# Ten of 64 Toeplitz convolutions written as three float32r products, with fillers and moved steps at the front

## The chip, the cores and the metric

The kernel runs on one core of one Trainium2 chip. The metric is the device time of one execution in microseconds. A core has TensorE (PE, matrix products; its weight loads are listed apart as PEld), VectorE (DVE), ScalarE (ACT), GpSimd (POOL) and the queue engine SyncE (SP), which issues most of the DMAs. Each engine works through its own list of instructions in order and waits on semaphores that other engines raise.

## The reference, cut to what matters

```python
def reference(x, fside_S2_0, ctx_2048, g_xattn, g_ffn, L0_xattn_k, L0_ffn_Wr, L0_ffn_We, L0_ffn_be):
    x = x + tanh(g_xattn) * xattn(layernorm(x), k, bias=fside_S2_0, x1=ctx, x2=ctx, num_heads=8)
    x = x + tanh(g_ffn)   * ffn(layernorm(x), Wr, We, be)
    return x
# x, ctx: (16, 128, 256); k: (16, 256); We: (8, 256, 256)
# xattn: kv[b,h,i,j,l] = v[b,h,i,l] * x2[b,h,j,l]          (h: 16 heads, i and j: 8 each)
#        y  = causal convolution of kv along l with k[h]   (length 256) + kv * bias[h,i]
#        out[b,h,j,l] = sum over i of y[b,h,i,j,l] * x1[b,h,i,l]
# ffn:   logits = x @ Wr, the top 2 of 8 experts, softmax of the two as gates,
#        out = sum over e of gate_e * (x @ We[e] + be[e])
```

All of it is float32.

## The kernel before, in words

**Tiles.** The work is cut into 16 tiles of 128 rows, two tiles to a group g, so 8 groups. A group has 8 convolution steps ("heads" in the code, n = 8g + h, 64 in all). Step n forms the products kv (128 by 512) of one v block and one context block, multiplies them on PE with a Toeplitz matrix of the filter k (the two halves of the 256 positions: one product with 512 columns and one with 256), and DVE weighs the result Y by the context into z_sb. After four steps DVE sums them (`reduce`, L828) into mixT. PE transposes mixT, DVE adds it to x (`residual`), ACT and DVE normalise it, PE transposes it (`transpose_xn`), ACT rounds it to float32r (xnT_hi) and DVE takes the rest (xnT_lo, `rest_xn`, L858).

**Units.** A group has 8 units of two experts. A unit is six float32r products of 512 columns on PE (L702 to L704: hi by hi, hi by lo, lo by hi, for two halves of the contraction). Even units are gated and added on DVE (`add`, L905 and L908), odd ones are scaled by their gate on ACT (`weigh_unit`, L586) into a ring `ge` of GES = 8 tiles and summed on GpSimd (`add_gated`, L448 and L452).

**Slots.** The order of every engine is written out by hand over 84 slots. Slot n holds convolution n (up to 63), and unit k stands in slot 20 + k, so from slot 20 to 63 each slot has one convolution and one unit. The other steps have a slot in the table of AT_ constants: (12,) means slot 8g + 12; a pair such as (-6, 3) means 8g - 6, with slot 3 for group 1. All engines go by slot numbers, but GpSimd takes `add_gated` seven slots late (POOL_LEAD), so it runs several slots ahead of PE: its product kv for slot n may be made as soon as the ring of KVS = 8 kv tiles has room. Within a slot each engine takes the steps in the order in which its loop lists them.

**Gates.** PE's `route` (slot 8g + 19) gives the logits, DVE's `top_two` picks two, ACT's `logistic` gives their weights, and GpSimd's `gates` (its slot 8g + 25, for group 0 slot 24) writes the gates which DVE's `add` of the unit in slot 8g + 20 needs. `round_gates` (ACT, 8g + 21) and `gates_rest` (GpSimd, 8g + 26) split the gates for the transposition and the product with the expert biases, `expert_bias`; ACT's `keep_bias` (8g + 24, L573) copies the result into the sum to which GpSimd adds.

**Skip term.** DVE's `biased` (8g - 2), GpSimd's `products` (8g + 3), DVE's `skip_sum` (8g + 3) and GpSimd's `skip_term` (8g + 7 and 8g + 10) give the part kv * bias.

**Banks.** Y has three PSUM banks, so convolution n waits for the weighing of n - 3. M has two banks for units, so unit k waits for the addition of unit k - 2. T has two banks for the transpositions in turn, so `transpose_xn` of group 0 waits until DVE's `biased` (L799) of group 2 has read its bank.

**Front.** PE begins with 16 transpositions of the identity (WARM_UP, L745) and, after the two first transpositions of v, four more (WARM_MORE, L749). ACT rounds the expert weights in slots 5 to 12 and writes their negative; two accumulating DMAs that GpSimd issues in slots 15 and 21 (WE_REST, L475) turn it into the rest we_lo.

The convolution before:

```python
pe.matmul(y, toep[:, n % H, 0:P], m, start=True, stop=False)
pe.matmul(y[:, lower:], toep[:, n % H, P:L], m[:, 0:lower], start=False, stop=True).then_inc(y_s, 1)
```

Each of these float32 products appears in the profile as two instructions (L681: 128 for 64 products; L682 likewise).

## Time and profile before

| | |
|---|---|
| Median of 3 runs | 218.32 us (218.24 to 219.41) |
| Profiled execution, its own time | 215.51 us |
| Its span in the profile | 213.7 us |
| Busy: PE, DVE, POOL, ACT | 95%, 80%, 71%, 54% of the span |
| Share of PE in the chain that ended last | 81% |
| Matrix instructions, as many weight loads | 836 |
| Mean granted TensorE clock | 0.992 |

The profiled execution is one run; its own time is the span and 1.8 us around it. A busy share is the time in which the engine had an instruction under way; matmuls overlap, so a duration of one is longer than the distance to the next. The distance is read best in the chain of waits, which counts from end to end. The granted clock is 1.00 at TensorE's full 2.4 GHz and 0.50 at 1.2 GHz.

### The profile page before, as it was taken

Reading aid. Unit: us, or ns where it says so; the run is one execution under the profiler, and the core shown is the slowest. Engines: PE = TensorE matmul, PEld = TensorE weight load, DVE = VectorE, ACT = ScalarE, POOL = GpSimd, SP = SyncE. Lnnn points to the kernel's source line nnn. Section 1 sums busy time; section 2 is a strip of 40 time slices with the busy share of each in tenths; the row PEclk is TensorE's granted clock in tenths of the full one; section 3 lists DMA queues with packets and bytes.
Section 4 is the critical chain, followed back from the end, with each engine's and each line's share of the span. In section 5 each row is a group of like instructions: output and inputs, shape, how many; then the busy total and the mean of one; then the engine's idle time right before and its main releaser. Section 6 shows DMA issues by size and latency. Waiting matters only on the chain.

```text
span 213.7 us, 3055 instructions
## 1 busy us (share of the span) xinstructions
PE 203.6 (95%) x836; PEld 144.7 (68%) x836; DVE 171.0 (80%) x345; ACT 116.2 (54%) x274; POOL 151.2 (71%) x199
## 2 busy tenths in 40 slices
PE   6899795999999999999999999999999999999993
PEld 6555352677677766787668766777677767878872
DVE  3479899989987899589996899689995899755444
ACT  3647998258633685527643676426323643785520
POOL 2798969958477975979766975979776543747653
PEclk9999999699999999999999999999999999999999
DMA  5899929090000000000000000000000000000001
GB/s 159 240 376 380 390 76 173 15 184 2 0 3 25 0 25 0 3 26 2 25 0 25 3 26 0 0 25 2 28 0 25 2 28 0 25 23 3 29 25 49
DMA packets 8513, 12.91 MB, mean 60 GB/s; under 512 B 1280, under 2 KB 5808, under 8 KB 8496
## 3 DMA queue, kind: packets, MB, share of 16 engines
q1 hardware_dynamic: 7952, 10.61, 14.6%
q0 software_dynamic: 544, 2.10, 5.6%
q8 instruction: 7, 0.11, 0.2%
q14 instruction: 10, 0.08, 0.1%
HBM read 8.51 MB, written 2.10 MB: 50 GB/s over the span
## 4 chain that ended last, share of the span: by engine, by line
PE 81%; DVE 6%; DMA 5%; SPq 4%; issue 2%; ACT 2%; DVEq 0%
PE Y L681 19%; PE M L702 12%; PE M L704 11%; PE M L703 11%; PE Y L682 10%; DMA x_sb<-in_x 5%; PE T L658 4%; PE R L727 3%; PE Y L702 3%; PE Y L704 3%; PE Y L703 3%; DVE mixT L828 2%; DVE z_sb L818 2%; PE R L740 2%; SPq L333 1%
## 5 line engine op out<-in xcount | busy, mean ns | idle before, releaser
L315 POOL TENSOR_TENSOR kv<-vT,cT 128x512 f32<-128x512 f32 x63 | 67.7, 1102 | 5.3 <-DVE vT L918 4.7
L681 PE MATMUL Y<-kv,toep 128*128 128x512 f32 x128 | 67.4, 609 | 0.1
L448 POOL TENSOR_TENSOR we_f<-we_f,ge 128x256 f32<-128x256 f32 x60 | 44.1, 736 | 22.8 <-ACT we_f L573 18.1
L818 DVE TENSOR_TENSOR z_sb<-Y,cT 128x512 f32<-128x512 f32 x64 | 43.4, 683 | 13.1 <-PE Y L682 13.1
L702 PE MATMUL M<-we_hi,xnT_hi 128*128 128x512 f32 x104 | 47.1, 453 | 0.0
L682 PEld LDWEIGHTS Y<-kv,toep 128*128 128x128 f32 x128 | 24.8, 194 | 31.8 <-issue 31.8
L704 PE MATMUL M<-we_hi,xnT_lo 128*128 128x512 f32 x104 | 41.1, 395 | 0.0
L703 PE MATMUL M<-we_lo,xnT_hi 128*128 128x512 f32 x104 | 40.9, 393 | 0.0
L828 DVE TENSOR_REDUCE mixT<-z_sb 128x256 f32<-128x2304 f32 x16 | 40.7, 2541 | 0.0
L682 PE MATMUL Y<-kv,toep 128*128 128x256 f32 x128 | 38.6, 384 | 0.0
L586 ACT ACTIVATE ge<-M,gate 128x256 f32<-128x256 f32 x52 | 21.6, 467 | 27.8 <-issue 14.2
L681 PEld LDWEIGHTS Y<-kv,toep 128*128 128x128 f32 x128 | 24.2, 195 | 5.0 <-POOL kv L315 0.4
L702 PEld LDWEIGHTS M<-we_hi,xnT_hi 128*128 128x128 f32 x104 | 19.7, 189 | 5.3 <-issue 1.7
L704 PEld LDWEIGHTS M<-we_hi,xnT_lo 128*128 128x128 f32 x104 | 19.6, 188 | 4.5
L703 PEld LDWEIGHTS M<-we_lo,xnT_hi 128*128 128x128 f32 x104 | 19.7, 190 | 2.9
L408 POOL TENSOR_TENSOR z_sb<-u_sb,cT 128x256 f32<-128x256 f32 x16 | 11.0, 686 | 10.4 <-DVE u_sb L807 10.4
L398 POOL TENSOR_TENSOR w_sb<-vbT,cT 128x512 f32<-128x512 f32 x8 | 10.2, 1276 | 8.6 <-DVE vbT L799 8.6
L545 ACT ACTIVATE tdiff<-diff 128x2 f32<-128x2 f32 x8 | 1.6, 204 | 25.5 <-DVE diff L875 25.5
L905 DVE SCALAR_TENSOR_TENSOR we_f<-M,gate,we_f 128x256 f32<-128x256 f32 x14 | 6.7, 479 | 10.2 <-PE M L704 7.4
L908 DVE SCALAR_TENSOR_TENSOR we_f<-M,gate,we_f 128x256 f32<-128x256 f32 x26 | 12.6, 484 | 0.9
L515 ACT ACTIVATE v_sb<-x_sb,shift,rstd 128x256 f32<-128x256 f32 x15 | 8.2, 593 | 8.1 <-DVE shift L785 8.1
L452 POOL TENSOR_TENSOR we_f<-we_f 128x256 f32<-128x256 f32 x15 | 11.0, 733 | 2.2
(94 smaller groups left out, 301.2 us busy)
## 6 DMA issues: line engine op xcount, KB each, us to landing
cT<-in_ctxt SPq DMA_DIRECT2D x8, 256.0 KB, 7.1
we_f<-in_we SPq DMA_DIRECT2D x4, 512.0 KB, 9.5
we_lo<-we_f POOLq DMA_DIRECT2D x2, 1024.0 KB, 9.1
out<-we_f SPq DMA_DIRECT2D x16, 128.0 KB, 1.7
toep<-in_toep SPq DMA_DIRECT2D x3, 512.0 KB, 9.0
x_sb<-in_x SPq DMA_DIRECT2D x3, 512.0 KB, 8.0
toep<-in_toep SPq DMA_DIRECT2D x2, 256.0 KB, 4.7
x_sb<-in_x SPq DMA_DIRECT2D x2, 128.0 KB, 2.2
```

The source lines that it names most:

```text
L315: return eng.tensor_tensor(kv[:, (HG * g + h) % KVS], vi, cj, ALU.mult)
L408: pool.tensor_tensor(z_sb[:, tile % 2, :, :, :, J], u, cj, ALU.mult).then_inc(ninth_s, 1)
L448: pool.tensor_tensor(acc2[:, a], acc2[:, a], ge[:, n % GES], ALU.add).then_inc(sum_s, 1)
L586: act.activation(ge[:, n % GES], m[:, e % 2], ACT.Copy, scale=gate[:, g % 2, t, e:e + 1]).then_inc(gated_s, 1)
L681: pe.matmul(y, toep[:, n % H, 0:P], m, start=True, stop=False)
L682: pe.matmul(y[:, lower:], toep[:, n % H, P:L], m[:, 0:lower], start=False, stop=True).then_inc(y_s, 1)
L702: pe.matmul(o, xnT_hi[:, g % 2, t, n], we_hi[:, n, e:e + 2], start=(n == 0), stop=False)
L703: pe.matmul(o, xnT_hi[:, g % 2, t, n], we_lo[:, n, e:e + 2], start=False, stop=False)
L704: last = pe.matmul(o, xnT_lo[:, g % 2, t, n], we_hi[:, n, e:e + 2], start=False, stop=(n == LB - 1))
L818: dve.tensor_tensor(z_sb[:, tile % 2, q, :, :, 0:J], Y[n % Y_BANKS][:].rearrange("p n (j i) -> p n j i", i=J), ci.broadcast_to([P, NB, J, ...
L828: dve.tensor_reduce(mixT[:, g % 2, t].rearrange("p n h j -> p h n j"), z_sb[:, tile % 2], op=ALU.add, axis=mybir.AxisListType.X).then_inc( ...
L908: dve.scalar_tensor_tensor(out=acc[:, a], in0=m[:, 1], scalar=gate[:, g % 2, t, e + 1:e + 2], in1=acc[:, a], op0=ALU.mult, op1=ALU.add).th ...
```

## The change: what it does

- **Convolutions 26, 30, 34, ... 62** (ten, those of heads 2, 6, 10 and 14 from slot 24 on) are computed as float32r: toep and kv are each split into a rounded part and the rest, and three products (hi by hi, hi by lo, lo by hi) of 512 and three of 256 columns stand in place of one float32 product of each width.
- ACT rounds four toep blocks of 128x256 (slots 17 to 20) and ten kv tiles of 128x512 (three slots ahead of the convolution). GpSimd forms four rests of toep (slots 22 to 25) and ten rests of kv (in slot n + 1, behind the kv product of that slot).
- The ring `ge` goes from 8 to 6 tiles.
- PE's fillers: 14 instead of 16 at the start, six behind each of the two first transpositions of v instead of four behind both, and eight new ones ahead of the wait of `transpose_xn` of group 0.
- Steps get other slots: `biased` 8g - 3, `skip_sum` 8g + 2 (first one in slot 1), `normalise1` 8g + 14, `round_xn` 8g + 17 (behind `keep_bias`), `gates` 8g + 23 and `gates_rest` 8g + 24 on GpSimd (first ones 23 and 25), the two accumulating DMAs in slots 14 and 16, the rest of wr in 18 and that of the expert biases in 21. The statistics of group 1 go from slot 1 to slot 0.

```diff
--- before.py
+++ after.py
@@ -59,12 +59,16 @@
-GES = 8
+GES = 6
...
-WARM_UP, WARM_MORE = 16, 4
+SPLIT_HEADS = (2, 6, 10, 14)
+SPLIT_FROM = 24
+SPLIT_RING = 2
+ADD_TOEP, ADD_TOEP_REST, ADD_KV, ADD_KV_REST = 17, 22, 3, 1
+WARM_UP, WARM_MORE, WARM_XN = 14, (6, 6), 8
@@ -73,15 +77,16 @@
-AT_STATS, AT_ROOT, AT_SCALES, AT_NORM = ((-10, 1), (-10, 1)), (-10, 1), (-9, 1), (-8, 1)
-AT_V, AT_BIASED, AT_SKIP, AT_SKIP_SUM = (-6, 3), (-2, 4), (3, 8), (3, 10)
-AT_MIX, AT_RESIDUAL, AT_ROOT1, AT_SCALES1, AT_NORM1 = (12,), ((12,), (12,)), (13,), (13,), (15,)
-AT_XN, AT_ROUND, AT_REST = (16,), (16,), (16,)
+AT_STATS, AT_ROOT, AT_SCALES, AT_NORM = ((-10, 0), (-10, 0)), (-10, 0), (-9, 1), (-8, 0)
+AT_V, AT_BIASED, AT_SKIP, AT_SKIP_SUM = (-6, 3), (-3, 4), (3, 8), (2, 10)
+AT_MIX, AT_RESIDUAL, AT_ROOT1, AT_SCALES1, AT_NORM1 = (12,), ((12,), (12,)), (13,), (13,), (14,)
+AT_XN, AT_ROUND, AT_REST = (16,), (17,), (16,)
...
-POOL_GATES, POOL_GATES_REST, FIRST_GATES = (25,), (26,), 24
+POOL_GATES, POOL_GATES_REST, FIRST_GATES = (23,), (24,), 23
...
-FIRST_SKIP, FIRST_SUM, POOL_LEAD, LAST_LEAD = 2, 2, 7, 2
-AT_TANH, AT_GAINS, WE_ROUND, WE_REST, OTHER_REST = 1, 3, 5, (15, 21), 17
+FIRST_SKIP, FIRST_SUM, POOL_LEAD, LAST_LEAD = 2, 1, 7, 2
+ADD_BE_REST = 21
+AT_TANH, AT_GAINS, WE_ROUND, WE_REST, OTHER_REST = 1, 3, 5, (14, 16), 18
@@ -102,6 +107,11 @@
+def split_index(n):
+    return SPLIT.index(n) if n in SPLIT else None
@@ -130,6 +140,7 @@
+SPLIT = [n for n in range(SPLIT_FROM, HEADS) if n % H in SPLIT_HEADS]
@@ -167,6 +178,10 @@
+        toep_hi = sb("toep_hi", [P, len(SPLIT_HEADS), L], F32R)
+        toep_lo = sb("toep_lo", [P, len(SPLIT_HEADS), L], F32R)
+        kv_hi = sb("kv_hi", [P, SPLIT_RING, NB * PAIR], F32R)
+        kv_lo = sb("kv_lo", [P, SPLIT_RING, NB * PAIR], F32R)
@@ -257,6 +272,7 @@
+        toep_hi_s, toep_lo_s, kv_hi_s, kv_lo_s = sem("toep_hi_ready"), sem("toep_lo_ready"), sem("kv_hi_ready"), sem("kv_lo_ready")
@@ -313,6 +329,10 @@
+        def kv_row(n):
+            return kv[:, n % KVS].rearrange("p n i j -> p (n i j)")
@@ -390,6 +410,20 @@
+            def toep_rest(k):
+                pool.wait_ge(toep_hi_s, k + 1)
+                pool.tensor_tensor(toep_lo[:, k], toep[:, SPLIT_HEADS[k]], toep_hi[:, k].bitcast(F32), ALU.subtract).then_inc(toep_lo_s, 1)
+            def kv_rest(n):
+                f = split_index(n)
+                pool.wait_ge(kv_hi_s, f + 1)
+                pool.wait_ge(kv_s, n)
+                if f >= SPLIT_RING:
+                    pool.wait_ge(y_s, SPLIT[f - SPLIT_RING] + 1)
+                pool.tensor_tensor(kv_lo[:, f % SPLIT_RING], kv_row(n), kv_hi[:, f % SPLIT_RING].bitcast(F32), ALU.subtract).then_inc(kv_lo_s, 1)
@@ -456,6 +490,10 @@
+                if slot - ADD_KV_REST in SPLIT:
+                    kv_rest(slot - ADD_KV_REST)
+                if 0 <= slot - ADD_TOEP_REST < len(SPLIT_HEADS):
+                    toep_rest(slot - ADD_TOEP_REST)
@@ -476,6 +514,7 @@
+                if slot == ADD_BE_REST:
@@ -585,6 +624,19 @@
+            def round_toep(k):
+                h = SPLIT_HEADS[k]
+                act.wait_ge(toep_s[max(m for m in range(5) if (0, 2, 4, 8, 12)[m] <= h)], 16)
+                act.activation(toep_hi[:, k], toep[:, h], ACT.Copy).then_inc(toep_hi_s, 1)
+            def round_kv(n):
+                f = split_index(n)
+                act.wait_ge(kv_s, n)
+                if f >= SPLIT_RING:
+                    act.wait_ge(y_s, SPLIT[f - SPLIT_RING] + 1)
+                act.activation(kv_hi[:, f % SPLIT_RING], kv_row(n), ACT.Copy).then_inc(kv_hi_s, 1)
@@ -592,6 +644,10 @@
+                if slot + ADD_KV in SPLIT:
+                    round_kv(slot + ADD_KV)
+                if 0 <= slot - ADD_TOEP < len(SPLIT_HEADS):
+                    round_toep(slot - ADD_TOEP)
@@ -676,8 +732,20 @@
-                m = kv[:, n % KVS].rearrange("p n i j -> p (n i j)")
+                m = kv_row(n)
...
+                if n in SPLIT:
+                    f, k = split_index(n), SPLIT_HEADS.index(n % H)
+                    pe.wait_ge(toep_lo_s, k + 1)
+                    pe.wait_ge(kv_lo_s, f + 1)
+                    hi, lo = kv_hi[:, f % SPLIT_RING], kv_lo[:, f % SPLIT_RING]
+                    terms = [(toep_hi[:, k], hi), (toep_hi[:, k], lo), (toep_lo[:, k], hi)]
+                    for t, (w, o) in enumerate(terms):
+                        pe.matmul(y, w[:, 0:P], o, start=(t == 0), stop=False)
+                    for t, (w, o) in enumerate(terms):
+                        last = pe.matmul(y[:, lower:], w[:, P:L], o[:, 0:lower], start=False, stop=(t == len(terms) - 1))
+                    last.then_inc(y_s, 1)
+                    return
@@ -711,6 +779,9 @@
+                if g == 0:
+                    for _n in range(WARM_XN):
+                        pe.transpose(M[0][:, 0, 0:P], ident[:], ident[:])
@@ -745,8 +816,8 @@
-            for _n in range(WARM_MORE):
-                pe.transpose(M[0][:, 0, 0:P], ident[:], ident[:])
+                for _n in range(WARM_MORE[t]):
+                    pe.transpose(M[0][:, 0, 0:P], ident[:], ident[:])
...
```

## Rows read from the trace of the kernel before

**Rows 1.** The page's busy times by engine.
```profile
PE 203.6 (95%) x836; PEld 144.7 (68%) x836; DVE 171.0 (80%) x345; ACT 116.2 (54%) x274; POOL 151.2 (71%) x199
```

**Rows 2.** One group's period: stretch, busy PE, PEld, DVE, ACT, POOL, clock, DMA, GB/s.
```profile
56.50:80.90 24.40, 24.40 (x103) 17.42 (x102) 21.21 (x42) 13.52 (x34) 18.67 (x25) 1.00 0.03 11
```

**Rows 3.** The chain in order of time, slot 40 onwards: start us, us, what.
```profile
105.03 0.86 PE Y L681 x2
105.89 0.43 PE Y L682 x2
106.32 0.44 PE T L658 x4
...
108.08 0.23 PE M L702
```

**Rows 4.** Timeline of PE, products of 16 columns in `route`: start, duration, what.
```profile
91.45 0.26 PE L727 MATMUL R<-wr_parts,xnT_hi 128*128 128x16 f32 x1
91.56 0.26 PE L727 MATMUL R<-wr_parts,xnT_lo 128*128 128x16 f32 x1
```

**Rows 5.** Groups of instructions by line and shape: busy us, mean ns, idle before.
```profile
L315 POOL TENSOR_TENSOR kv<-vT,cT 128x512 f32<-128x512 f32 x63 | 67.7, 1102 | 5.3 <-DVE vT L918 4.7 <-ACT vT L522 0.5
...
L448 POOL TENSOR_TENSOR we_f<-we_f,ge 128x256 f32<-128x256 f32 x60 | 44.1, 736 | 22.8 <-ACT we_f L573 18.1
...
L398 POOL TENSOR_TENSOR w_sb<-vbT,cT 128x512 f32<-128x512 f32 x8 | 10.2, 1276 | 8.6 <-DVE vbT L799 8.6
...
L630 ACT ACTIVATE we_hi<-we_f 128x512 fp32r<-128x512 f32 x8 | 4.9, 616 | 0.0
```

**Rows 6.** Line 785 on DVE: duration ns min/median/max, first and last start.
```profile
L785 DVE SCALAR_TENSOR_TENSOR shift<-mv,rstd x9: 159/783/915, 4.2 to 130.2; 128x2 f32<-128x2 f32 x7, 128x1 f32<-128x1 f32 x2
```

**Rows 7.** Timeline of PE at the front, 25 to 38 us.
```profile
25.98 0.66 PE L658 MATMUL T<-ident,v_sb 128*128 128x128 f32 x4 [1.35 <-ACT v_sb L515]
...
34.35 0.59 PE L682 MATMUL Y<-kv,toep 128*128 128x256 f32 x2
...
37.50 0.87 PE L658 MATMUL T<-ident,xn 128*128 128x128 f32 x3 [2.56 <-DVE vbT L799]
```

**Rows 8.** Busy time and granted clock behind that wait, columns as in rows 2.
```profile
37.50:38.50 1.00, 1.00 (x5) 1.00 (x6) 0.97 (x3) 0.00 (x0) 1.00 (x1) 0.50 0.06 16
```

**Rows 9.** The chain in order of time at the front.
```profile
9.37 9.68 DMA x_sb<-in_x
...
37.50 1.09 PE T L658 x4
38.59 1.71 PE Y L681 x2
40.30 0.78 PE Y L682 x2
...
44.09 0.79 PE R L727 x8
...
51.66 0.43 PE Y L682 x2
```

**Rows 10.** Timeline of DVE behind the front.
```profile
41.70 0.67 DVE L858 TENSOR_TENSOR xnT_lo<-T,xnT_hi 128x512 fp32r<-128x512 f32 x1
...
44.13 0.69 DVE L818 TENSOR_TENSOR z_sb<-Y,cT 128x512 f32<-128x512 f32 x1 [0.56 <-PE Y L682]
...
50.48 0.48 DVE L908 SCALAR_TENSOR_TENSOR we_f<-M,gate,we_f 128x256 f32<-128x256 f32 x1
```

**Rows 11.** Timelines of DVE, PE, POOL and DVE where additions meet units and gates.
```profile
110.70 0.48 DVE L908 SCALAR_TENSOR_TENSOR we_f<-M,gate,we_f 128x256 f32<-128x256 f32 x1
...
112.94 0.48 PE L702 MATMUL M<-we_hi,xnT_hi 128*128 128x512 f32 x1
...
121.86 0.22 POOL L420 TENSOR_TENSOR gate<-gk 128x16 f32<-128x16 f32 x1
...
122.29 0.48 DVE L905 SCALAR_TENSOR_TENSOR we_f<-M,gate,x 128x256 f32<-128x256 f32 x1
```

## The prediction

> **What bounds the kernel now.** I read the page's busy times first: TensorE is busy for 95% of the span [rows 1]. A busy share alone proves little, since its durations overlap. The chain of waits comes next: in order of time it is one PE step after another [rows 3], 81% of it by the table above. Cut by groups, a period of eight slots lasts 24.40 us, with PE busy in all of it, DVE in 21.2, GpSimd in 18.7 and ACT in 13.5 [rows 2]. From slot 17 to the end PE never stands, so every microsecond taken off PE there moves the end, as long as DVE and GpSimd keep up. The same chain gives PE's true distances: a convolution is 0.86 + 0.43 = 1.29 us, four transpositions 0.44, one float32r product of 512 columns 0.23 [rows 3]. The front is different. PE stands for 2.56 us before the transpositions of xn, waiting for DVE's vbT [rows 7], and what follows runs at half clock, 0.50 granted against 1.00 in the steady period [rows 8, 2].
>
> **The split convolutions.** One replaces 1.29 us by three products of 512 and three of 256 columns. The first are priced by the units' product, which has the same form: 3 x 0.23 = 0.69. No float32r product of 256 columns is in the trace. From below: products of 16 columns with a full weight load each follow each other every 0.11 us [rows 4], so no product with its own load is cheaper. From above: it cannot cost more than one of 512, 0.23. The float32 passes scale with their columns (0.86 for two of 512, 0.43 for two of 256), so half of 0.23, 0.12, is nearest; I take 0.12. The convolution becomes 0.69 + 0.36 = 1.05, a gain of 0.24, and ten give 2.4 us. With 0.11 they give 2.7; with 0.23 they cost 0.9.
>
> The page "TensorE: Matmul & The Clock Gate" of the Trainium skill, section "Back-to-back issue gap", has a product at full clock take its columns at 2.4 GHz and 2.5 ns, which is 216 ns for 512 and 109 ns for 256. The trace does not agree for 512 (0.23), so its 256 may be low as well; by it a split convolution would take an estimated 0.97 us and ten would gain 3.2.
>
> **What feeds them.** ACT rounds a 128x512 tile in 0.62 us [rows 5], ten times, and four half-sized ones: under 8 us on an engine with 10.9 us idle in every period [rows 2]. The rounding stands three slots (8 us) ahead of PE, so it is off the path. GpSimd's rest of kv reads two contiguous tiles of 512 like w_sb, 1.28 us; the cheaper neighbour is kv with 1.07 to 1.10 [rows 5], and from above I keep twice the dearer row, 2.6, because the operand is one that ACT has just written. I take 1.28. Two in a period make 18.7 + 2.6 = 21.3 us of a period that shrinks to 24.4 - 0.5 = 23.9. The cover is GpSimd's lead and its idle time, 5.7 us a period now [rows 2]. Behind `kv_rest(n)` in its queue stand the products kv from n + 2 on, the skip term and the gates. The first kv rest waits for ACT, which reaches slot n - 3 about when GpSimd is in slot n + 1; this costs some of its lead and not PE's time. The four toep rests (half of 1.28 each, 2.6 us in all, slots 22 to 25) fall before the gated additions begin to fill the engine, and the two extra waits on PE are met long before. Cost: 0. If that cover were gone, each late microsecond would be PE's.
>
> **The gates.** This is the tightest place: the gate is ready at 122.08 and DVE uses it at 122.29 [rows 11], so 2.6 us more on GpSimd would be late by 2.4. Moving `gates` two slots forward takes it past two kv products and one pair of additions, 2 x 1.10 + 2 x 0.74 = 3.7 us [rows 5], more than the 2.6 added. It then waits for ACT's weights about as now. `gates_rest`, also two slots forward, will stand a microsecond for `round_gates`, which takes GpSimd's free time from 2.6 to about 1.5 us a period. `skip_sum`, `biased` and `keep_bias`, each earlier in its queue, shorten waits of GpSimd, which stands before its additions for `keep_bias` and before `products` for `biased` [rows 5]. `round_xn` behind `keep_bias` comes 0.6 us later, but DVE is still in its 2.5 us sum then. Ring GES of six: an odd unit needs the additions of the unit six slots before, and GpSimd has done these. The two accumulating DMAs and the small rests only change places in GpSimd's queue at the front, where the kv products are slots ahead of PE; the second DMA goes five slots forward, past kv products of 1.10 each [rows 5], and can only land sooner for unit 2, while GpSimd at worst stands a microsecond more for ACT's last rounding. All zero for PE.
>
> **The front.** ACT waits until 19.05 for x, a transfer of 9.68 us [rows 9], and DVE behind it works nearly without a gap; so whatever the 14, 6 and 6 fillers do to the first convolutions (0.4 us less at the start, 0.4 more before the first, perhaps an earlier full clock) is absorbed: 0. Moving the statistics of group 1 to slot 0 leaves ACT's order as it is: 0. `biased` in slot 13 goes ahead of one weighing, so vbT is there 0.6 us sooner; then xn is the last that PE waits for, and it is ready just before 37.5 as well, so I count nothing (at most 0.15). The eight fillers are the main edit. The last convolution before ends at 34.94 [rows 7]; eight transpositions at 0.11 (0.44 for four, [rows 3]) last until 35.8 and leave 1.7 us idle in place of 2.56. A wait of 1.35 at 25.98 left the clock up: four transpositions took 0.66 there, while three took 0.87 after 2.56 [rows 7]. 1.7 is a little nearer to the first, so I take the clock as kept. Then the transpositions and convolution 17 take 0.44 + 1.29 = 1.73 instead of 1.09 + 1.71 + 0.78 = 3.58 [rows 9], which is 1.85 less.
>
> What is late next: `route` needs xnT_lo, which DVE, with no gap before it, finishes at 42.35 [rows 10]. PE reached route at 44.09 [rows 9], so 1.74 is all that passes. The second limit is unit 2, which needs DVE's addition ended at 50.96 [rows 10]. PE was there at 52.09 [rows 9]; with 1.74 less it arrives at 50.35. DVE will have moved up by the 0.56 us in which it waited for convolution 19 [rows 10], to 50.4. Both let 1.7 through. I take 1.7 for the front, bounds 0 (the clock falls) and 1.9. In the periods behind, DVE ends an addition at 111.18 that PE needs at 112.94 [rows 11], 1.8 us of room; 0.5 of it goes to the shorter period.
>
> **Sum.** 2.4 + 1.7 = 4.1 us. The profiled execution took 215.51 us (span 213.7 and 1.8 around it) and would take 211.4. The median of the runs, 218.32, is 2.8 us above it; the profile does not say where these lie, so I subtract the same 4.1: **214.2 us**.
>
> **Rivals.**
> *The clock falls anyway.* For it: 1.7 us idle is more than the 1.35 that was harmless. Only the 2.4 of the split convolutions remain: 218.3 - 2.4 = 215.9.
> *The 256-column product costs as much as one of 512* because six weight loads stand where four stood. For it: a load is busy for 144.7 / 836 = 0.17 us [rows 1]; against: 16-column products every 0.11 [rows 4]. Then 218.3 + 0.9 - 1.7 = 217.5.
> *DVE is held up by GpSimd.* DVE's small operation of L785 takes 0.16 at its shortest and 0.78 in the median [rows 6]; the long ones lie beside GpSimd's tensor operations. There are three such a period. If GpSimd's 14% more work adds 0.5 to each, DVE gives up 1.5 of its 1.3 us of room, 0.2 in each of five periods, and at the front, where DVE limits, 1.0: 218.3 - 4.1 + 2.0 = 216.2.
> The Trainium skill's "GPSIMD Engine Reference", section "Specifications", states that GpSimd shares its SBUF interfaces with VectorE, against instructions in a 2-port mode or with two SBUF inputs. By that rule the move of work to GpSimd speaks against this change; the long median of L785 agrees with it.
> *GpSimd becomes the bound (slower).* Its place is `kv_rest` in slots 27, 31, ...; it decides from 2.6 us each, where 18.7 + 5.2 reaches the period of 23.9. At 3.8 us each, GpSimd needs 26.3, is 2.4 late in each of five periods, 12 in all; some 5 are covered by its lead, 7 reach PE through late gates and kv rests: 218.3 - 4.1 + 7 = 221.2. Against: no row of this size takes over 1.3 us [rows 5].
>
> **Numbers.** Forecast 0.61, with a range of its own of 213.2 to 215.2 (0.11 to 0.15 for the product, front 1.4 to 1.9); clock falls 0.12; DVE held up 0.11; dear 256 columns 0.06; GpSimd bound 0.06; and 0.04 that the 2.8 us between profile and median shift by themselves. A change within 0.5% (217.2 to 219.4) can hardly be told from none. Faster 0.80: the forecast, the clock, most of the DVE case and a little of the rest; same 0.12; slower 0.08. Range: 212.3 to 217.3, from ten convolutions at 0.11 with a median nearer to its profile, up to the dear product.
>
> **What would show it.** PE's chain: 0.23 and about 0.12 in the ten convolutions, 1.05 each; no clock of 0.50 behind slot 16; route at about 42.4; PE without idle from then on; GpSimd busy some 21.3 us a period; gates ready before DVE's first addition. It is wrong if PE waits for kv_lo or for an addition in the steady part, if the half clock is still there, or if the 256-column products lie 0.15 us apart or more.

## The result, and what the profile after shows

The changed kernel takes 213.0 us (median of 20 runs, 211.84 to 214.52). The kernel before took 218.14 us beside it (20 runs, 213.43 to 219.41). The runs of before lie in clusters, 3 at 213.4 to 213.8, 4 at 215.1 to 215.8 and 13 at 218.0 to 219.4; the changed kernel has no high cluster. The ratio, 0.9911 with a 95% interval of [0.9882, 0.994] and so some 1.9 us, leaves the 13 late runs of before out. The profiled executions lie 2.6 us apart: 215.51 us before, 212.88 after (span 213.7 and 211.1). So three numbers need an explanation: 2.6 us in the profiles where 4.1 was forecast, a median that fell by 5.1, and 213.0 where 214.2 was forecast.

The page of the changed kernel, busy times and GpSimd's new group (answers to [rows 1, 5]):
```profile
PE 201.8 (96%) x870; PEld 146.8 (70%) x870; DVE 167.2 (79%) x345; ACT 123.0 (58%) x288; POOL 166.4 (79%) x213
...
L425 POOL TENSOR_TENSOR kv_lo<-kv,kv_hi 128x512 fp32r<-128x512 f32 x10 | 12.9, 1286 | 1.7 <-ACT kv_hi L638 1.7
```
GpSimd took on 15.2 us of work (151.2 to 166.4), 34 more matmuls run in 1.8 us less busy time, and the rest of kv costs 1.286 us each, the 1.28 that was taken.

The chain in order of time, one split convolution (answers to [rows 3]):
```profile
62.58 0.69 PE Y L744 x3
63.28 0.35 PE Y L746 x3
```
Three products of 512 columns and three of 256: 1.04 us where the float32 form takes 0.86 + 0.43. Ten of them give 10 x 0.25 = 2.5 us, which is nearly the whole 2.6.

The chain at the front (answers to [rows 9]):
```profile
22.85 2.35 issue
25.20 0.68 DVE z_sb L889
...
29.08 2.05 PE Y L749 x2
31.13 0.56 PE Y L750 x2
...
39.03 0.66 PE T L714 x4
39.69 0.86 PE Y L749 x2
40.55 0.43 PE Y L750 x2
...
44.00 0.79 PE R L798 x8
44.79 0.96 PE Y L749 x2
```
Two places are to be compared. Behind the transpositions of xn the clock now stays up: 0.66 + 0.86 + 0.43 = 1.95 us instead of 1.09 + 1.71 + 0.78 = 3.58, and that saves 1.63. But they start at 39.03 instead of 37.50, 1.53 later. What is left is 0.1: the convolution behind `route` starts at 44.79 instead of 44.09 + 0.79 = 44.88. And the half clock has not gone, it has moved: two passes of 512 columns take 2.05 at 29.08.

TensorE's timeline names the new gap, in the changed kernel:
```profile
26.46 0.66 PE L714 MATMUL T<-ident,v_sb 128*128 128x128 f32 x4 [2.75 <-ACT v_sb L554]
...
29.08 2.05 PE L749 MATMUL Y<-kv,toep 128*128 128x512 f32 x2 [0.23 <-DVE z_sb L889]
...
37.12 1.04 PE L784 MATMUL M<-ident 128*128 128x128 f32 x8
39.03 0.66 PE L714 MATMUL T<-ident,xn 128*128 128x128 f32 x4 [0.88 <-ACT xn L574]
```
At the same place TensorE stood 1.35 before [rows 7]; now it stands 2.75 for v. The last two lines are the eight fillers, which do what they were put there for: 0.88 idle instead of 2.56. The clock in both stretches (columns: busy us of PE, PEld, DVE, ACT, POOL; granted clock; DMA; GB/s; answers to [rows 8]) and in a period (answers to [rows 2]):
```profile
28.40:29.40 1.00, 0.77 (x3) 0.35 (x2) 1.00 (x2) 1.00 (x4) 1.00 (x2) 0.50 0.00 0
37.00:40.00 3.00, 2.12 (x16) 1.57 (x15) 2.93 (x9) 1.98 (x6) 2.28 (x3) 1.00 1.03 184
77.00:101.00 24.00, 24.00 (x109) 17.83 (x108) 20.48 (x42) 14.70 (x37) 21.27 (x27) 1.00 0.04 12
```

Who makes v late? "issue" in the chain means that the engine waited for nothing that the profile shows. The timeline of VectorE in the changed kernel puts it into one small instruction:
```profile
22.51 0.17 DVE L854 RECIPROCAL rstd<-sd 128x2 f32<-128x2 f32 x1 [1.17 <-ACT sd L541]
22.71 2.57 DVE L856 SCALAR_TENSOR_TENSOR shift<-mv,rstd 128x2 f32<-128x2 f32 x1
25.20 0.68 DVE L889 TENSOR_TENSOR z_sb<-Y,cT 128x512 f32<-128x512 f32 x1
```
`shift`, two elements per partition, takes 2.57 us and ends at 25.28. GpSimd's timeline beside it, the changed kernel:
```profile
21.12 4.14 POOL L331 TENSOR_TENSOR kv<-vT,cT 128x512 f32<-128x512 f32 x4
28.09 1.35 POOL L513 DMA_DIRECT2D we_lo<-we_f  x1 [2.83 <-ACT we_lo L687]
```
Its unbroken run of products ends at 21.12 + 4.14 = 25.26. In the profiled execution of before the same instruction got through sooner, in the midst of such a run (first VectorE, then GpSimd, both before):
```profile
23.10 0.92 DVE L785 SCALAR_TENSOR_TENSOR shift<-mv,rstd 128x2 f32<-128x2 f32 x1
```
```profile
21.90 5.17 POOL L315 TENSOR_TENSOR kv<-vT,cT 128x512 f32<-128x512 f32 x5
```
Five products in 5.17 us put a border between two of them near 21.90 + 2 x 1.03 = 23.97 (an estimate); it ended at 24.02. So this instruction, which the change does not touch, seems either to slip in at a border or to stand until the run ends.

How much of that reaches v depends on when x, a DMA's load, is there. ACT's first reading of it, before and then after:
```profile
19.08 0.42 ACT L494 ACTIVATE copied<-x_sb 128x256 f32<-128x256 f32 x1 [1.46 <-DMA x_sb<-in_x]
```
```profile
18.69 0.42 ACT L533 ACTIVATE copied<-x_sb 128x256 f32<-128x256 f32 x1 [1.99 <-DMA x_sb<-in_x]
```
From there to the transpositions of v it is 6.90 us before and 7.77 after, so the stall costs 0.87. The seventeen traces of this study agree: 6.89 to 6.91 us in the twelve in which `shift` took up to 1.03 us or was rewritten, and 7.52 to 8.73 in the five in which it took 2.32 to 3.53. But x itself is there at anything from 18.25 to 20.11; why is open. Single profiled executions can therefore differ by some tenths of a us for this reason alone; where it matters below, the time is given.

But the stall explains only a part of the gap. TensorE resumed at 26.46 instead of 25.98, 0.48 later, and idled 1.40 longer; the other 0.92 is that it arrived earlier, at 26.46 - 2.75 = 23.71 instead of 24.63. Why, its first convolution shows. Before, then after, timelines of TensorE:
```profile
8.15 1.92 PE L681 MATMUL Y<-kv,toep 128*128 128x512 f32 x2
9.86 0.74 PE L682 MATMUL Y<-kv,toep 128*128 128x256 f32 x2
```
```profile
8.03 1.02 PE L749 MATMUL Y<-kv,toep 128*128 128x512 f32 x2
8.89 0.59 PE L750 MATMUL Y<-kv,toep 128*128 128x256 f32 x2
```
Two passes of 512 columns take 2.05 us where 0.50 is granted and 1.02 where 1.00 is, so before began at about half speed and the changed kernel at full speed. This is read from the durations alone: the profile's column of the granted clock stands at 1.00 over the first 11 us in both, and so the start does not count in the mean clock either. With the new fillers TensorE comes sooner to a wait whose data come no sooner.

### The profile page after: what moved, and what is told of

The parts are those of the page before. It is cut to its first block, busy times and chain, and to the rows that moved or that the text cites. A ratio compares the mean times of both kernels' runs of the same rounds, so it can differ in the third digit from the quotient of the medians.

```text
span 211.1 us, 3180 instructions
## 1 busy us (share of the span) xinstructions
PE 201.8 (96%) x870; PEld 146.8 (70%) x870; DVE 167.2 (79%) x345; ACT 123.0 (58%) x288; POOL 166.4 (79%) x213
## 4 chain that ended last, share of the span: by engine, by line
PE 81%; DMA 4%; SPq 4%; DVE 3%; ACT 3%; issue 3%; DVEq 0%; ACTq 0%
PE Y L749 16%; PE M L770 12%; PE M L772 11%; PE M L771 11%; PE Y L750 8%; DMA x_sb<-in_x 4%; PE T L714 4%; PE Y L744 3%; PE R L798 3%; PE Y L770 3%; PE Y L772 3%; PE Y L771 3%; PE Y L746 2%; PE R L811 2%; SPq L353 1%
## 5 line engine op out<-in xcount | busy, mean ns | idle before, releaser
L331 POOL TENSOR_TENSOR kv<-vT,cT 128x512 f32<-128x512 f32 x63 | 68.6, 1109 | 4.8 <-DVE vT L989 4.8
L749 PE MATMUL Y<-kv,toep 128*128 128x512 f32 x108 | 56.4, 603 | 0.3 <-DVE z_sb L889 0.2
L770 PE MATMUL M<-we_hi,xnT_hi 128*128 128x512 f32 x104 | 45.9, 441 | 0.0
L750 PEld LDWEIGHTS Y<-kv,toep 128*128 128x128 f32 x108 | 20.8, 193 | 26.5 <-issue 26.5
L750 PE MATMUL Y<-kv,toep 128*128 128x256 f32 x108 | 32.7, 385 | 0.0
L749 PEld LDWEIGHTS Y<-kv,toep 128*128 128x128 f32 x108 | 19.9, 192 | 4.7 <-issue 0.9
L425 POOL TENSOR_TENSOR kv_lo<-kv,kv_hi 128x512 fp32r<-128x512 f32 x10 | 12.9, 1286 | 1.7 <-ACT kv_hi L638 1.7
L486 POOL TENSOR_TENSOR we_f<-we_f 128x256 f32<-128x256 f32 x15 | 10.9, 728 | 2.1
L574 ACT ACTIVATE xn<-x,shift,rstd 128x256 f32<-128x256 f32 x16 | 8.7, 592 | 5.5 <-DVE shift L923 5.4
L442 POOL TENSOR_TENSOR z_sb<-u_sb,cT 128x256 f32<-128x256 f32 x16 | 11.8, 736 | 0.0
```

The costliest lines, as they stand in the source:

```text
L331: return eng.tensor_tensor(kv[:, (HG * g + h) % KVS], vi, cj, ALU.mult)
L425: pool.tensor_tensor(kv_lo[:, f % SPLIT_RING], kv_row(n), kv_hi[:, f % SPLIT_RING].bitcast(F32), ALU.subtract).then_inc(kv_lo_s, 1)
L770: pe.matmul(o, xnT_hi[:, g % 2, t, n], we_hi[:, n, e:e + 2], start=(n == 0), stop=False)
```

## The experiments

None of the kernels leaves work out. Each ran beside the kernel before. The changed kernel did not run again beside them, so a comparison with its 213.0, or of two variants of different sessions, is weaker than the ratios. Theory A: the split is worth 2.5 us and the front's gain was eaten by `shift` standing behind GpSimd; it has two tensor inputs in SBUF. Theory B: the split alone would be worth less, because gates or kv rests come late without the moved slots. Theory C: the early fillers cause the longer gap before v. Theory D, formed after twelve kernels: whether the first convolution runs at half or at full clock picks the cluster of a run.

**Each half alone.** First the ten split convolutions, with every slot and filler as before:
```diff
 AT_STATS, POOL_GATES, POOL_GATES_REST, WE_REST, ADD_BE_REST, ...   # the values of before
-WARM_UP, WARM_MORE, WARM_XN = 14, (6, 6), 8
+WARM_UP, WARM_MORE, WARM_XN = 16, (0, 4), 0
```


> The ten split convolutions with their feeding steps and the ring of six, but all slots and fillers as before. Theory A (the split gives its 2.5 us, 1.04 against 1.29 us each in the trace of after, and the front gave nothing because one two-input operation of DVE, shift at slot 7, stood 2.57 us behind GpSimd's kv products): about 2.5 us under the kernel before in like executions, PE still at half clock once in the front. Theory B (the old slots of the gates can't carry GpSimd's added work): gates come some 2 us late, PE waits for additions in every group from the fourth on, and the kernel is no faster than before.

Measured: 214.29 us (212.29 to 217.5, 12 runs), before beside it 216.58 (29 runs), ratio 0.9933 [0.9883, 0.9984]; profiled 212.58, which is 2.9 under before's 215.51; x was there 0.32 us sooner (18.76 against 19.08), which leaves 2.6. TensorE's timeline there:
```profile
25.66 0.66 PE L714 MATMUL T<-ident,v_sb 128*128 128x128 f32 x4 [1.06 <-ACT v_sb L554]
...
37.06 0.74 PE L714 MATMUL T<-ident,xn 128*128 128x128 f32 x4 [2.56 <-DVE vbT L870]
```
`shift` took 0.19 in this execution, v was early, and the old gap of 2.56 with its half clock is back. So the split brings its 2.5 by itself in the profile; the ratio, with an interval of 0.3 to 2.5 us, allows that at its edge. The rest answers theory B. By the groups of GpSimd in this kernel, part of its added work came out of its own waiting (for the weights that ACT has gated it waited 13.3 us, 18.1 before):
```profile
L482 POOL TENSOR_TENSOR we_f<-we_f,ge 128x256 f32<-128x256 f32 x60 | 44.4, 740 | 18.2 <-ACT we_f L612 13.3
...
L416 POOL TENSOR_TENSOR toep_lo<-toep,toep_hi 128x256 fp32r<-128x256 f32 x4 | 3.8, 958 | 0.0
```
The gate was ready at 120.43 and VectorE used it at 120.64: 0.2 of margin, as in [rows 11]. Moving the gates was not needed. But five of the twelve runs lie at 215.6 to 217.5 us, so the late executions are still there.

The other half, with no convolution split:
```diff
-SPLIT = [n for n in range(SPLIT_FROM, HEADS) if n % H in SPLIT_HEADS]
+SPLIT = []
```


> The fillers, slots and ring of the changed kernel, no split convolution. Theory A (front gain is decided by whether DVE's shift at slot 7 gets in between GpSimd's products): 0 to 1.7 us under the kernel before, period 24.40 us again, and the profile shows that operation either about 0.9 us or over 2 us long, with convolution 20 about 2 us later in the second case. Rival (the eight fillers give 1.7 us each time, and the split loses it again later): 1.7 us faster.

Measured: 215.29 (214.32 to 216.73, 12 runs), ratio 1.0017 [0.9981, 1.0053], profiled 215.27: the front brings 0.2 in the profile, and x was there 0.38 us sooner in it (18.70), so it brings nothing. `shift` took 2.44 us at 22.72. TensorE idled 2.74 before v at 26.34, went to half clock there and reached xn at 38.91, as in the full change. There is no split in this kernel, so GpSimd's new work is not what holds `shift`. And 12 runs within 2.4 us have no high cluster either: the loss of the high cluster belongs to the front. This kernel has all of the front's edits at once; the moved steps alone were never run.

**The instruction itself.** The same arithmetic with one tensor input and a pointer scalar per column, in three places (`shift`, `shift1`, `diff`), put into the kernel before and into the changed one:
```diff
-dve.scalar_tensor_tensor(out=shift[:, o], in0=mv[:, o, 0], scalar=-1.0, in1=rstd[:, o], ...)
+for c in range(o.start, o.stop):
+    last = dve.tensor_scalar(shift[:, c:c + 1], mv[:, c, 0:1], rstd[:, c:c + 1], -1.0, ALU.mult, ALU.mult)
```


> The kernel before with three small operations of DVE (shift, shift1, diff) rewritten from two tensor inputs to one tensor input and a pointer scalar, two instructions of one column each. Theory A: none lasts over 0.2 us; the runs lose the long stalls, so the spread from 213.4 to 219.4 us shrinks and the median falls by 3 us or more. Rival (the spread comes from the start of the clock or from DMA): spread and median stay within 1 us.

Measured: 214.86 (212.75 to 216.22, 12 runs) against 216.58; ratio 0.9974 [0.9935, 1.0014]; profiled 214.68. The pair took 0.34 us at 22.88. The ratio can't be told from 1 and the 3 us expected of theory A did not come, but the runs at 218 and more, 14 of 29 of before beside it, are gone; the highest lie at 216.1 to 216.2. That fits theory A for a part of the high cluster.

> The changed kernel with the same three operations rewritten to one tensor input. Theory A: the 2.57 us at slot 7 become 0.3, DVE's front moves up by about 2 us, the clock no longer falls at 27 us, and the median is 1.5 to 3 us under the changed kernel's 213.0. Rival (DVE is bound anyway and the wait only moves): within 0.5 us of it.

Measured: 211.89 (210.3 to 214.0, 6 runs), ratio 0.9825 [0.9769, 0.9882], 1.1 under the changed kernel; profiled 212.48. `shift` took 0.34, yet TensorE stood 3.15 us before v at 26.07, and the clock fell. In this execution x was there only at 19.18, 0.49 later than in the changed kernel's, and TensorE had come to the wait at 22.92, sooner than its 23.71. So the stall is a part of the gap and not all of it, and theory A, which expected 1.5 to 3 us, was too narrow. The two runs with a mean clock of 0.999 took 210.3 and 210.4 us, the four with 0.984 to 0.992 took 211.8 to 214.0.

**The early fillers.** The changed kernel with the first fillers of before:
```diff
-WARM_UP, WARM_MORE, WARM_XN = 14, (6, 6), 8
+WARM_UP, WARM_MORE, WARM_XN = 16, (0, 4), 8
```


> The changed kernel with the first fillers as in the kernel before (16, then none and four); the eight before transpose_xn stay. Theory C (the early fillers bring TensorE to full clock from the first convolution, so it finishes convolution 10 about 0.9 us sooner, its idle time before the transposition of v at 26 us grows from 1.35 to 2.7 us, and the clock falls there): idle before that transposition is 1.3 to 2 us, granted clock 1.00 through 26 to 31 us, and the kernel is 0.5 to 1.5 us under the changed one where DVE's shift does not stand. Theory A alone (the 2.57 us of the shift): the idle time stays above 2.5 us and nothing is gained.

Measured: 213.84 (212.75 to 214.12, 6 runs), ratio 0.9927 [0.9877, 0.9978]. The gap before v was 3.57, longer than 2.75, with `shift` at 2.48 us. I took theory C as fallen. That was too soon: in this execution the first convolution ran at full clock with the old fillers too (1.02 us at 7.91), and TensorE came to the wait at 23.15. The run did not separate what it was made for; the last three kernels do.

**A cover for the gap before v.** Sixteen transpositions ahead of `transpose_v` of group 2:
```diff
+if g == 2:
+    for _n in range(16):
+        pe.transpose(M[0][:, 0, 0:P], ident[:], ident[:])
 wait_v(pe, g, NT - 1)
```


> The changed kernel with sixteen more identity transpositions before TensorE's wait for v of group 2 (slot 10), 1.7 us of the gap. Theory C: the clock stays at 1.00 at 26 to 31 us, convolutions 11 and 12 take 1.29 us each instead of 1.5 to 2.6, and some 1 us is gained; the shift of 2.4 to 2.6 us remains where it is. Rival: DVE is late by the shift alone, TensorE's slow stretch lies beside it, under 0.3 us gained.

Measured: 213.38 (211.71 to 214.96, 6 runs), ratio 0.9906 [0.984, 0.9972], profiled 214.44: no gain, where theory C expected 1 us. TensorE in this kernel:
```profile
26.35 0.66 PE L714 MATMUL T<-ident,v_sb 128*128 128x128 f32 x4 [1.00 <-ACT v_sb L554]
...
38.92 0.66 PE L714 MATMUL T<-ident,xn 128*128 128x128 f32 x4 [1.94 <-ACT xn L574]
```
The clock stood at 1.00 from 24 to 32 us. But xn depends on VectorE and ACT, which were as late as before (`shift` 2.32, `shift1` 1.25), so TensorE only came earlier to the next wait, stood there for 1.94, and the clock fell at 39 us instead. Here a cover without earlier data moved the half clock.

Both together, the three rewritten instructions and the sixteen transpositions, as in the diffs above:

> Both: one tensor input for shift, shift1 and diff, and the sixteen fillers in slot 10. Theories A and C together: neither the stall nor the half clock, route of group 0 about 42.4 us, unit 0 near 45, median near 210.3 us, that is 2.5 us or more under the changed kernel and 1.5 under the one with one input alone. Rival (ACT and the x transfer bound the front): within 0.5 us of the version with one input alone, 211.9.

Measured: 210.27 (209.82 to 211.54, 6 runs), ratio 0.9778 [0.9728, 0.9829]. This is the fastest version of the study, 2.7 under the changed kernel. Its timeline of TensorE:
```profile
22.79 1.91 PE L724 MATMUL M<-ident 128*128 128x128 f32 x16
25.16 0.66 PE L714 MATMUL T<-ident,v_sb 128*128 128x128 f32 x4 [0.46 <-ACT v_sb L554]
...
33.84 1.04 PE L787 MATMUL M<-ident 128*128 128x128 f32 x8
35.90 0.65 PE L714 MATMUL T<-ident,xn 128*128 128x128 f32 x4 [1.03 <-ACT xn L574]
```
and its window from 24 to 44 us, columns as above:
```profile
24.00:44.00 20.00, 18.51 (x86) 12.26 (x85) 19.33 (x40) 15.46 (x36) 18.00 (x21) 1.00 0.77 172
```
The clock is full throughout, and unit 0 starts at 43.62 instead of 46.62: 3.0 us, which is what the profiled executions differ by (212.88 and 209.82). Of this 0.4 is that x was there sooner, 18.25 against 18.69; the medians give 2.7.

**The high cluster.** The eight fillers of the change in the kernel before, in `transpose_xn`:
```diff
+if g == 0:
+    for _n in range(8):
+        pe.transpose(M[0][:, 0, 0:P], ident[:], ident[:])
 pe.wait_ge(xn_s, NT * (g + 1))
```

> The kernel before with the eight fillers ahead of transpose_xn of group 0 and nothing else: the predicted 1.7 us by itself. Theory C says it gives 1 to 1.7 us in like executions, since here no other edit makes a new gap: 213.4 to 214 in place of 215.1 to 215.7. Rival (the clock falls on 1.7 us idle as well): within 0.5 us of the kernel before, half clock at 37 us.

Measured: 216.16 (6 runs, three at 214.2 to 214.5 and three at 217.8 to 218.5), ratio 0.9962 [0.9893, 1.0032]. Its low runs, with a mean clock of 0.998 to 1.00, are some 1 us under those runs of before beside it that have 0.992, 215.1 to 215.6 (two more of before had 1.00 without the fillers, at 213.5 and 214.7). So in the old front the fillers bring about 1 and not 1.7, and the 213.4 to 214 expected did not come. The late runs gain less: their median is 218.3, that of the five late ones of before beside it 218.6. Its profiled execution, 217.79 us, is one of the late ones and shows what one of these is. VectorE, then GpSimd:
```profile
22.66 3.53 DVE L788 SCALAR_TENSOR_TENSOR shift<-mv,rstd 128x2 f32<-128x2 f32 x1
```
```profile
21.02 5.16 POOL L315 TENSOR_TENSOR kv<-vT,cT 128x512 f32<-128x512 f32 x5
```
The instruction ends at 26.19 and GpSimd's run of five at 26.18. TensorE stands 4.59 us before v, and its clock is 0.50 from 27 to 31. It had come to the wait at 22.79; its first convolution ran at full clock (1.02 us at 7.54). The changed kernel's run has four products, since its first accumulating DMA was moved one slot forward and GpSimd waits there for ACT; so a stall that lasts until the run ends would be about one product, 1.03 us, shorter (an estimate). To test that, the kernel before with that DMA alone moved:
```diff
-WE_REST = (15, 21)
+WE_REST = (14, 21)
```


> The kernel before with the first accumulating DMA in GpSimd's slot 14 instead of 15, and nothing else. Theory A': DVE's two-input shift at slot 7, when it misses GpSimd's gaps, stands until GpSimd's run of kv products ends (3.53 us behind five products in a slow execution of the kernel before with fillers, 2.4 to 2.6 behind four in the changed one). The DMA has to wait for ACT and ends that run one product sooner, so the late executions near 218.2 us become about 217 and the median drops by about 1 us, while the early ones near 215.5 stay. Rival: the late executions come from elsewhere and the two clusters stay where they are.

Measured: 217.42 (214.84 to 218.32, 12 runs) against 218.25 (17 runs) beside it; ratio 1.0003 [0.9954, 1.0053]. The high cluster came down from mostly 218.0 to 219.2 to mostly 217.2 to 217.6, by some 0.8 us, and stayed a cluster. The shorter run can be a part of the answer, not the whole. Its profiled execution, 214.84 us, is of the low cluster (`shift` 0.43), so no trace shows what held its late runs.

**What each part is worth in the fast version.** Taken out of it one at a time, the eight fillers and the split:
```diff
-WARM_UP, WARM_MORE, WARM_XN = 14, (6, 6), 8
+WARM_UP, WARM_MORE, WARM_XN = 14, (6, 6), 0
```


> The fastest version so far (one tensor input, sixteen fillers in slot 10) without the eight fillers ahead of transpose_xn. If a gap of over 1.9 us is what lets the clock fall there (it held at 1.69 and less and fell at 1.94, 2.06 and 2.56 in the traces), TensorE idles about 1.9 us at 34 to 36 us, the clock falls in most executions and the kernel is 1 to 1.7 us slower, 211.3 to 212. Rival: the gap is short enough by itself and the fillers are worth nothing, 210.3.

Measured: 210.6 (210.05 to 211.83, 6 runs): 0.3 more than 210.27. The gap before xn was 1.90 and the clock held, so the 211.3 to 212 expected did not come; in two runs, at 211.8, the mean clock was 0.992 instead of 1.00. The profiled executions differ by 0.78 (210.60 and 209.82), and x was 0.76 later in this one (19.01). Here the fillers are an insurance.

```diff
-SPLIT = [n for n in range(SPLIT_FROM, HEADS) if n % H in SPLIT_HEADS]
+SPLIT = []
```


> The fastest version without its ten split convolutions: the front alone with no stall and no half clock. If the split is worth 10 x 0.25 us at any place, this takes 210.3 + 2.5 = 212.8. Rival (GpSimd's 15 us less work or DVE give some back): 211.5 or less.

Measured: 212.94 (212.37 to 213.63, 6 runs) against 210.27 with it: the split is worth 2.7 by the medians. The profiled executions differ by 3.37 (213.19 and 209.82), and x was 0.83 later in this one (19.08), which leaves 2.5.

**Which of the three instructions.** With the sixteen transpositions, only `shift` rewritten; `shift1` stays as it is (so does `diff`):
```diff
 dve.scalar_tensor_tensor(out=shift1[:], in0=mv1[:, :, 0], scalar=-1.0, in1=rstd1[:],
                          op0=ALU.mult, op1=ALU.mult).then_inc(shift1_s, 1)
```

> Only the shift of the first norm rewritten to one tensor input, with the sixteen fillers; shift1 and diff as in the changed kernel. Theory A: the operation in slot 7 is the one that counts, so 210.3 to 211. Rival (shift1 at 35 us and diff at 46 us stand on the same path): 211.5 or more.

Measured: 213.24 (212.15 to 213.96, 6 runs), 3.0 above the version with all three. The timeline of VectorE in this kernel:
```profile
22.67 0.33 DVE L860 TENSOR_SCALAR shift<-mv,rstd 128x1 f32<-128x1 f32 x2
...
34.78 2.16 DVE L927 SCALAR_TENSOR_TENSOR shift<-mv,rstd 128x2 f32<-128x2 f32 x1
```
The sister `shift1`, on the way to xn, now stood for 2.16 us, to 36.94; GpSimd's products ran until 36.92. TensorE idled 2.85 before xn and fell to half clock. That only the instruction of slot 7 counts was wrong: `shift1` can be hit as well. (`diff` took 0.14 here.)

**The start.** Three kernels for theory D. The kernel before with the early fillers of the change and nothing else:
```diff
-WARM_UP, WARM_MORE = 16, 4
+WARM_UP, WARM_MORE = 14, (6, 6)
```


> The kernel before with the first fillers of the change (14, then 6 behind each first transposition, instead of 16 and 4); nothing else. In the profiled execution of before (215.51 us) the first convolution ran at half clock (1.92 + 0.74 us) and TensorE came to the wait for v at 24.63; in a late one (217.79) of the kernel with the eight fillers it ran at full clock and TensorE came there at 22.79. Theory D: the clock of the first convolution picks the cluster: a start at full clock brings TensorE 0.9 to 1.8 us earlier to a wait whose data come no sooner, the gap grows past what the clock survives, and VectorE stands as well. Then most or all runs lie in the high cluster, median 217.5 to 219.2. Rival E: only the instruction shift, standing behind GpSimd's run of five products, picks the cluster, whatever the start: then the runs split as those of before do, with some at 213.4 to 215.8 and the rest at 218 and above.

Measured: 217.54 (216.6 to 218.55, 10 runs), before beside it 216.74 (215.05 to 219.24, 19 runs), ratio 1.0055 [1.0002, 1.0107]. No run is left at 215, and all ten have a mean granted clock of 0.982 to 0.984. TensorE in it:
```profile
7.76 1.02 PE L681 MATMUL Y<-kv,toep 128*128 128x512 f32 x2
...
25.72 1.12 PE L658 MATMUL T<-ident,v_sb 128*128 128x128 f32 x4 [2.86 <-ACT v_sb L515]
...
38.56 0.76 PE L658 MATMUL T<-ident,xn 128*128 128x128 f32 x4 [2.57 <-DVE vbT L799]
```
`shift` took 0.30 here and v came early, at 25.72, yet TensorE had been waiting since 22.86. The half clock comes twice, at v and at xn. The opposite start, four fillers in all:
```diff
-WARM_UP, WARM_MORE = 16, 4
+WARM_UP, WARM_MORE = 4, 0
```


> The kernel before with only 4 fillers at the start and none ahead of the first convolution, so that TensorE always begins at half clock. Theory D: TensorE comes to the wait for v at 24.6 or later, the gap is 1.4 or less, no run lies at 218 or above; the median is 213.5 to 216. Rival E: the runs split as before, about half at 218 and above.

Measured: 214.84 (213.46 to 218.18, 10 runs), ratio 0.9912 [0.9856, 0.9969]. One run of ten is above 215.6, at 218.18. TensorE in it:
```profile
7.33 2.05 PE L681 MATMUL Y<-kv,toep 128*128 128x512 f32 x2
...
25.85 0.65 PE L658 MATMUL T<-ident,v_sb 128*128 128x128 f32 x4 [1.24 <-ACT v_sb L515]
```
The fillers at the start, and nothing else, move the runs of the old kernel between clusters: with more of them all ten lie at 216.6 or above, with fewer nine of ten at 215.6 or below. The traces give the step between. In all nine kernels with 14, 6 and 6 fillers the first product of 512 columns took 1.02 us, in the two with four it took 2.04 and 2.05, and in the six with 16 and 4 it took 1.91 or 1.92 four times and 1.02 twice. That supports theory D, though two details missed: it expected no run at 218 or above with four fillers, and five runs of the kernel with more fillers, at 216.6 to 217.0, lie between the clusters. Sixteen fillers less at the start bring the kernel before 1.9 us by the median, with an interval of 0.7 to 3.1 by the ratio. The rival, that `shift` alone decides, would have left runs of both clusters in both kernels. `shift` adds to it: the ten runs lie at 216.6 to 217.0 and at 218.0 to 218.6, the profiled one with 0.30 for `shift` is the lowest, and with `shift` rewritten the old kernel's upper runs had come down to 216.2. The mean granted clock of a run falls with the time spent at half clock behind the start: runs of before beside these kernels with 0.992 lie at 215.1 to 216.3, those with 0.984 at 218.0 to 218.3, those with 0.974 at 219.1 to 219.2. It is not the only thing that sets the time: one run with 1.00 lies at 216.4.

The changed kernel with the same start:
```diff
-WARM_UP, WARM_MORE, WARM_XN = 14, (6, 6), 8
+WARM_UP, WARM_MORE, WARM_XN = 4, (0, 0), 8
```


> The changed kernel with the same cold start (4 fillers, none behind the first transpositions, the eight before xn kept). Theory D: TensorE comes to v about 0.9 us later than at 23.71, the gap shrinks from 2.75 to 1.9 or less, and where the clock then holds the profile and median fall by about 1 to 211.5 to 212.5 with fewer fillers than the change has. Rival E: v is as late as before because of shift, xn comes no sooner, and the median stays at 212.7 to 213.8.

Measured: 213.01 (212.12 to 215.08, 5 runs), ratio 0.9836 [0.9733, 0.9938]: no gain over 213.0. In the profiled execution (215.08, the slowest of the five, with x there only at 20.11) the gap before v was 1.37 and the clock held, as theory D has it, but `shift1` then stood 2.04 us, the gap before xn was 2.74, and the half clock came there. The 211.5 to 212.5 expected of D did not come. In the changed kernel, then, fewer fillers at the start alone bring nothing. Of its variants those with all three instructions rewritten gained, 1.1 us without and 2.4 to 2.7 with the cover before v.

## Why the prediction was right in part and wrong in part

*The split.* Right. Forecast 1.05 each and 2.4 in all, measured 1.04 and 2.5 in the chain, 2.7 by the medians of the two kernels that differ in it alone. The 256-column product costs 0.35 / 3 = 0.117, in the half of [0.11, 0.23] that was taken. The rival of the dear product is out.

*What feeds it.* Right. kv rests at 1.286, GpSimd 21.27 us busy in a period of 24.0 (21.3 of 23.9 forecast), TensorE busy in all of it. The toep rests take 0.73 each in the changed kernel (0.96 in the one with the split alone) and not 0.64, at no cost. The rival in which GpSimd becomes the bound is out.

*The gates.* No cost, as forecast, but "the tightest place" was misread. I added 2.6 us of work to a margin of 0.2 as if GpSimd had no slack ahead of it, though its groups showed it idle 18.1 us for ACT's weights [rows 5]. With the old slots the margin stayed 0.2. `gates_rest` stands 10.9 us over eight groups, 1.4 each (about 1 forecast).

*The front.* Wrong, and this is the term of the sum that failed: 1.7 forecast, 0.1 between the two profiled executions, and x was there 0.39 sooner in the second. The fillers before xn did what was reckoned: 1.63 saved against 1.85. What failed is the step ahead of it, that the 14, 6 and 6 fillers are "absorbed: 0" because "DVE behind it works nearly without a gap". They let TensorE begin at full speed and arrive 0.92 us sooner at the wait for v, whose data came no sooner; with v 0.48 later behind `shift`, a gap of 1.35 that the clock survived became one of 2.75 that it did not. The forecast looked at whether an earlier TensorE gains, and not at what it does to the length of the next wait, and its sum had nothing for a `shift` that stands. In the kernel before, that edit alone costs 0.8 us of the median (ratio 1.0055 [1.0002, 1.0107]). In the changed kernel the fillers are not the whole of it: with only four at the start it stayed at 213.01, and the front came forward only with the stall gone as well. How the loss divides between the two is open.

*The rival "DVE is held up by GpSimd".* It had the right mechanism from the right row, L785 with 0.16 at its shortest [rows 6], and the wrong price: I spread 0.5 us over every instance and added GpSimd's new work as the cause. In fact one instance on the path took 1.65 more than in the profile of before; about half of that was hidden, since in the kernel before ACT was busy rounding until 24.85 and took up v only then, 0.83 behind the end of `shift`; the steady periods lost nothing, and the stall was there without any new work. The same line of the changed kernel, columns as in [rows 6]:
```profile
L856 DVE SCALAR_TENSOR_TENSOR shift<-mv,rstd x9: 160/269/2566, 4.3 to 128.1; 128x2 f32<-128x2 f32 x7, 128x1 f32<-128x1 f32 x2
```
The median fell and the maximum rose from 0.92 to 2.57. The median of the group did not show it; the one instance on the path did.

*From profile to median.* Wrong, to the other side. The 2.8 us between the profiled 215.51 and the median 218.32 were carried over as if they were fixed. They were the distance between two clusters. The profiled execution of before had begun at half speed; that most of its other runs had not is argued from theory D, since they have no trace. The changed kernel begins at full speed by its fillers, so it is to be held against the upper cluster. What the runs show there adds up to less than the fall of 5.1, as an estimate: 2.5 for the split, 0.8 for the accumulating DMA and 0.3 for the fillers before xn (218.6 to 218.3 in late runs), 3.6 in all. The other 1.5 are not accounted for; the moved steps were not tried alone. The two errors partly cancel: 1.5 us too low in the profile (211.4 forecast, 212.88), 2.7 too high in the offset, hence 214.2 against 213.0. That the median came within the range is no proof of the sum.

What stays open: why TensorE begins at full speed in some executions of before and not in others, and why `shift` gets in at a border of GpSimd's products in one and not in the next. The two may hang together: all five traces in which `shift` stood began at full speed, and none of the five with the old `shift` that began at half speed shows it. GpSimd's run began at 21.0 to 21.4 us in the former and at 21.88 or later in the latter; but in the kernel before with the new fillers it began at 21.04 and `shift` took 0.30.

## What to carry to other kernels

Where the times fall into clusters or the profiled execution lies off the median, find out first what differs between executions, and don't subtract a forecast from the median. Being earlier on an engine that then waits for others is not free: it lengthens the wait, and where the clock falls behind it, the earliness costs. In the changed kernel a cover for the wait before v gained nothing alone; with the data made earlier too it did. And write small operations on the critical path with one tensor input and a scalar operand where GpSimd works in long runs.

## What the hardware showed that was not expected

A 128x2 operation of VectorE with two tensor inputs in SBUF took 0.14 to 0.19 us at its shortest, 2.32 to 2.57 in four traces behind a run of four GpSimd products and 3.53 in one behind a run of five, and in these five ended within 0.02 us of the end of GpSimd's run. In the other six traces with the old `shift` it took 0.19 to 1.03 and ended 0.04 to 0.06 behind a border between two products, if these are equally long. The same arithmetic with one tensor input and a pointer scalar took 0.33 or 0.34 for two columns in all six kernels that have it; none of its instances lasted over 0.22 us for a column. VectorE's product of 128x512, whose one operand lies in PSUM, took 0.68 beside the same runs. The Trainium skill, "GPSIMD Engine Reference", section "Specifications", names just this pairing: the SBUF interfaces are shared, with contention for instructions of VectorE with two SBUF inputs. The traces agree, and add that the wait can outlast several GpSimd instructions.

TensorE's granted clock fell from 2.4 to 1.2 GHz behind all fourteen idle gaps of 2.06 to 4.59 us before v or xn in the profiled executions and in one case behind 1.94, and stayed up behind 1.35, 1.48, 1.69 and 1.90. It differs between runs of one kernel: two of the changed kernel's 20 have a mean granted clock of 1.00, the others 0.984 to 0.992.
